# Attention value products issued for two slots at a time, with four probability buffers

## What was changed

`probs` gets four buffers where it had two. The value products of slots 0 and 1 are issued together in slot 2, those of 2 and 3 in slot 4, those of 4 and 5 in slot 6, and those of 6 and 7 in slot 0 of the next step. The output projection (`project_y`) goes from slot 4 to slot 5. Both halves of the value projection (`project_v`) go to slot 7, from slots 5 and 6. The ACT copy of the values goes to slot 7, behind the copy of the state; the DVE work behind the output projection moves by one slot.

```diff
-        probs = sb("probs", [P, 2, 4, S])
+        probs = sb("probs", [P, 4, 4, S])
...
-                                            v_sl[:, c.u, t, 4 * g + i, :], probs[:, j % 2, 2 * (i % 2) + i // 2, :],
+                                            v_sl[:, c.u, t, 4 * g + i, :], probs[:, j % 4, 2 * (i % 2) + i // 2, :],
...
+            def times_value_pair(c, j):
+
+                times_values(c, j)
+                times_values(c, j + 1)
...
                     if j == 0 and d:
-                        times_values(d, 7)
-                    if j > 0 and c:
-                        times_values(c, j - 1)
+                        times_value_pair(d, 6)
+                    if j in (2, 4, 6) and c:
+                        times_value_pair(c, j - 2)
...
                     if j == 4:
                         if b:
                             transpose_max(st, b, 0, "max0")
-                        if d:
-                            project_y(st, d)
-                    if j == 5 and b:
+                    if j == 5 and d:
+                        project_y(st, d)
+                    if j == 6 and e and st.base < LAST:
+                        transpose_state(st, e)
+                    if j == 7 and b:
                         project_v(st, b, 0)
-                    if j == 6:
-                        if e and st.base < LAST:
-                            transpose_state(st, e)
-                        if b:
-                            project_v(st, b, 1)
+                        project_v(st, b, 1)
...
-            times_values(last, 7)
+            times_value_pair(last, 6)
...
-                            if i == 0 and (c.base > 0 or j >= 2):
-                                act.wait_ge(pv_done, c.count(8, j - 1))
+                            if i == 0 and (c.base > 0 or j >= 4):
+                                act.wait_ge(pv_done, c.count(8, j - 3))
...
-                    if j == 6 and b:
-                        copy_values(b)
-                    if j == 7 and e and st.base < LAST:
-                        copy_state(e, misc[bank_of("x2_t")])
+                    if j == 7:
+                        if e and st.base < LAST:
+                            copy_state(e, misc[bank_of("x2_t")])
+                        if b:
+                            copy_values(b)
...
-                    if j == 5 and d:
+                    if j == 6 and d:
                         residual_sum(d)
-                    if j == 6 and d:
+                    if j == 7 and d:
                         output_statistics(d)
```

More of the change, by code:

```diff
@@ L1025, in step @@
                             act.wait_ge(st_ready, c.count(16, 2 * j + i + 1))
-                            if i == 0 and (c.base > 0 or j >= 2):
-                                act.wait_ge(pv_done, c.count(8, j - 1))
+                            if i == 0 and (c.base > 0 or j >= 4):
+                                act.wait_ge(pv_done, c.count(8, j - 3))
                             e_row = 1 - i
-                            nc.scalar.activation(probs[:, j % 2, 2 * e_row:2 * e_row + 2, :].rearrange("p i s -> p (i s)"),
+                            nc.scalar.activation(probs[:, j % 4, 2 * e_row:2 * e_row + 2, :].rearrange("p i s -> p (i s)"),
                                                  st_bank[e_row][:, :], ACT.Exp, scale=DK ** -0.5).then_inc(exp_done, 1)
```

## The computation

```python
# shapes: x, ctx (8, 256, 256); 16 heads, DK = 16
q, k, v = proj(layernorm(x), Wq, bq), proj(ctx, Wk, bk), proj(ctx, Wv, bv)
p_attn = softmax(einsum('bhqd,bhkd->bhqk', q, k) / sqrt(DK))
o = einsum('bhqk,bhkd->bhqd', p_attn, v)
x = x + tanh(g_xattn) * (merge_heads(o) @ Wo.T + bo)
# then, on layernorm(x): a four-layer network gives one coupling for each token,
# out = out + coupling * twist(out), three times over
x = x + tanh(g_ffn) * ffn(layernorm(x))
```

## Where the time went without the edit

| | before |
|---|---|
| median of 3 executions | 294.76 us (294.46 to 296.27) |
| profiled execution: time, span | 293.48 us, 291.6 us |
| TensorE (PE) busy | 250.4 us, 86% of the span |
| VectorE (DVE) busy | 194.3 us, 67% |
| ScalarE (ACT) busy | 169.2 us, 58% |
| GpSimd (POOL) busy | 115.7 us, 40% |
| mean granted TensorE clock | 0.939 |

### One profiled run, no edit

One profiled execution on the slowest core, in us unless ns is written; L12 is line 12 of the kernel. 1 busy time (PEld: TensorE's weight loads), 2 busy tenths in 40 slices (PEclk: granted clock), 3 DMA queues, 4 the chain that ended last, 5 costly groups with the idle time before them and its releaser, 6 DMA issues.

```text
span 291.6 us, 5597 instructions
## 1 busy us (share of the span) xinstructions
PE 250.4 (86%) x1916; PEld 169.3 (58%) x1916; DVE 194.3 (67%) x478; ACT 169.2 (58%) x364; POOL 115.7 (40%) x154
## 2 busy tenths in 40 slices
PE   2683569999999999999999999969869979999950
PEld 2572456656767667667677656536446855665520
DVE  7656757889797888787877883530320329797476
ACT  2261015766586586576667775645775465666692
POOL 8800710932264064154330510480191599950000
PEclk9998557999999999999999999969999999999995
DMA  5446732422503504303204200000000000000025
GB/s 159 131 143 223 233 84 76 134 88 81 206 15 113 183 25 144 131 8 126 94 4 147 74 4 2 3 2 0 2 0 2 0 0 0 1 2 1 0 83 208
DMA packets 24604, 21.41 MB, mean 73 GB/s; under 512 B 3793, under 2 KB 24529, under 8 KB 24561
## 3 DMA queue, kind: packets, MB, share of 16 engines
q1 hardware_dynamic: 23472, 20.39, 21.0%
q10 hardware_dynamic: 576, 0.52, 0.5%
q0 software_dynamic: 528, 0.14, 0.4%
HBM read 5.97 MB, written 2.10 MB: 28 GB/s over the span
## 4 chain that ended last, share of the span: by engine, by line
PE 76%; SPq 7%; DVE 5%; ACT 5%; issue 3%; DMA 3%; DVEq 1%; ACTq 0%
PE bank L559 17%; PE bank L649 11%; PE bank L589 10%; PE bank L692 9%; PE bank L721 8%; PE bank L553 6%; SPq L310 5%; PE bank L597 5%; PE bank L712 3%; PE bank L670 2%; PE bank L730 2%; DMA q_st<-max_t 2%; ACT probs L1029 1%; DVE k_lo L1270 1%; DVE x L1387 1%
## 5 line engine op out<-in xcount | busy, mean ns | idle before, releaser
L1206 DVE TENSOR_REDUCE neg_max<-bank 128x2 f32<-128x512 f32 x128 | 82.2, 684 | 30.7 <-PE bank L589 30.7
L1029 ACT ACTIVATE probs<-bank 128x512 f32<-128x512 f32 x128 | 69.9, 603 | 23.0 <-PE bank L597 22.9
L589 PE MATMUL bank<-k_st,q_st 63*128 63x256 f32 x256 | 49.1, 328 | 12.1 <-DVE neg_max L1206 8.1
L589 PEld LDWEIGHTS bank<-k_st,q_st 63*128 63x128 f32 x256 | 34.9, 201 | 28.1 <-issue 16.0
L597 PE MATMUL bank<-q_st,k_st 64*128 64x256 f32 x256 | 47.3, 316 | 2.2 <-ACT probs L1029 2.2
L649 PE MATMUL bank<-probs,v_sl 128*32 128x256 f32 x512 | 41.8, 398 | 0.6 <-ACT probs L1029 0.6
L597 PEld LDWEIGHTS bank<-q_st,k_st 64*128 64x128 f32 x256 | 33.4, 191 | 5.6 <-issue 3.0
L449 POOL TENSOR_TENSOR var_eps<-mean_var_all,eps 128x2 f32<-128x2 f32 x8 | 1.6, 196 | 85.5 <-DVE mean_var_all L1247 85.5
L721 PE MATMUL bank<-v_sl,w_sb 128*128 128x512 f32 x48 | 23.7, 616 | 1.9 <-ACT v_sl L947 1.4
L449 POOL TENSOR_TENSOR var_eps<-mean_var,eps 128x2 f32<-128x2 f32 x8 | 1.6, 195 | 49.8 <-DVE mean_var L1230 49.7
L495 POOL TENSOR_SCALAR xr<-x,mean_var_all,rstd_all 128x256 f32<-128x256 f32 x16 | 21.2, 1329 | 0.0
(11 more groups left out here) (188 smaller groups left out, 509.7 us busy)
## 6 DMA issues: line engine op xcount, KB each, us to landing
q_st<-q_hi SPq DMA_DIRECT2D x32, 128.0 KB, 2.1
k_st<-k_hi SPq DMA_DIRECT2D x32, 128.0 KB, 2.1
x_in<-in_x_dram SPq DMA_DIRECT2D x8, 256.0 KB, 2.9
c_in<-in_ctx_dram SPq DMA_DIRECT2D x8, 256.0 KB, 3.2
q_st<-q_lo SPq DMA_DIRECT2D x16, 128.0 KB, 2.1
k_st<-k_lo SPq DMA_DIRECT2D x16, 128.0 KB, 2.1
out_dram<-x SPq DMA_DIRECT2D x8, 256.0 KB, 2.2
q_st<-max_t SPq DMA_DIRECT2D x32, 8.0 KB
```

The costliest lines, as they stand in the source:

```text
L589: return nc.tensor.matmul(s1_bank[i][:, t * S:(t + 1) * S], q_st[b.ring][rows, j, t * P:(t + 1) * P], k_st[b.ring][rows, j, :], start=True ...
L1029: nc.scalar.activation(probs[:, j % 2, 2 * e_row:2 * e_row + 2, :].rearrange("p i s -> p (i s)"), st_bank[e_row][:, :], ACT.Exp, scale=DK ...
L1206: nc.vector.tensor_reduce(neg_max[:, j // 4, i, j % 4, :], s1_bank[i][:, :].rearrange("p (t s) -> p t s", t=TC), AX.X, ALU.max, negate=Tru ...
```

## Timing with the edit

Faster: a run takes 3.7% less time than it did.

The kernel after takes 285.1 us (median; 283.14 to 289.99), the kernel before 295.51 us beside it. The ratio is 0.9626, with a 95% interval of 0.9568 to 0.9685: about 11 us less by the ratio, 10.4 us by the medians and by the two profiled spans. The profiled execution of after took 283.14 us, with a span of 281.2 us and a mean granted clock of 0.954 (before: 291.6 us and 0.939).

The account below looks back on a forecast made before the run. TensorE was taken to bound the kernel; savings on paired value products and the slot seam, less shape changes and waits, net about 0.65 us a step, 4.5 us over some seven steps: 290.3 us, range 286.5 to 295 us.

Parts of the forecast that it names:

- over some seven steps in which TensorE is the limit: Full pipeline steps: a net gain of about 0.65 us each, over some seven steps, makes 4.5 us.
- A second block: Value products in pairs: behind a first block of the same shape, a second adds 0.3 us, saving 1.1 us a step.
- The direct change from scores to transposes: Odd slots: a new direct change from scores to transposes or projections costs 0.1 us each, 0.4 us a step.
- Waits of 0.3 us a step in the short slots 1 and 4: Slots 1 and 4, about 1.7 us long: DVE's maxima need 1.37 us in each, so waits cost 0.3 us a step.
- The passage from slot 7 to slot 0: Seam of slot 7 and slot 0: gains about 0.25 us more, because the value projection now fills slot 7.
- a late value copy that holds up the context transpose: ACT's value copy behind the state copy, plus pinched short slots, costs 0.4 us a step net: 298 us; slower chance 0.11.
- the stacking of the keys by DMA, named as a ceiling: Last keys before the next scores: 2.1 us to land leaves the first half about 1.4 us to spare, capping the gain.

Follow-up runs that it names:

- the kernel that differs from it in step 8 alone: The kernel after with the value projection back in slots 5 and 6 and its copy in slot 6, in step 8 only: 287.75 us, ratio to before 0.9757.

## Looking back

### Why the prediction was wrong

The direction was right and the size was not: 4.5 us were forecast (290.3 us), and about 11 us came (285.1 us).

The step that failed is the count, "over some seven steps in which TensorE is the limit". It priced the change in the full steps alone and put the last two steps of the pipeline, 8 and 9, in which fewer stages run, at nothing. Between the two traces the six full steps gave 4.39 us, close to the forecast; step 8 gave 1.83 us and step 9 another 4.05 us: 5.9 us that the prediction did not have, more than half of the 10.4 us between the traces.

**The main cause** has two parts. First, in the full steps, value products in pairs shorten a step from 20.55 to 19.84 us, but only together with both moves. The pairs alone left the step at 20.68 us and the kernel at 293.91 us (ratio 0.9976, interval 0.9933 to 1.0019); the moves alone left it at 20.75 us; the pairs with one of the two projections moved gave 20.66 and 20.63 us. The reason is in the trace of the pairs alone: a slot that loses its value block and has nothing but scores left takes 1.49 us as before, because the next scores wait 0.75 us for the two maxima on DVE. Pairs leave slot 7 bare in this way; the value projection fills it, but it comes from slots 5 and 6 and leaves slot 5 bare, where TensorE then waited 0.57 us; the output projection fills that one. Second, at the seam (the start of step 9), the DVE work behind the output projection (residual sum and statistics) runs one slot later. GpSimd waits for these statistics, and its addition to the residual input stands behind them in its list, so the addition starts after the subtraction on DVE and not across it: the subtraction pair takes 1.29 us, not 1.83 us, and the cast behind it 0.17 us, not 0.69 us. TensorE waits 0.87 us for the maxima instead of 2.21 us (DVE's two losses are 1.06 us of this), and its granted clock stays at 1.00 (2.4 GHz) where it fell to 0.50 (1.2 GHz) for 6 us. The same work, from the transpose of the maxima to the second block of products, takes 2.95 us instead of 5.10 us (6.11 us on the trace of before, less a value block of 1.01 us that now stands elsewhere); that block took 0.57 us at the full clock. Half the clock thus cost 2.6 us of step 9's 4.05 us. This was a long case: with the value projection alone moved to slot 7 in step 8 of the kernel before, the clock came back sooner (0.75 over the 6 us) and step 9 took 24.66 us, not 25.97 us.

Eight kernels were traced, once each: the two and six with parts of the change. All four with the output projection in slot 4 and the statistics in slot 6 lost the clock there (0.50 to 0.75 over 6 us), and all four with them in slots 5 and 7 kept it. The pairs are cleared of this, since both groups have kernels with and without them; so is the value projection, since moving it to slot 7 in step 8 of the kernel before left the wait at 2.33 us. The DVE work was not moved without the output projection, so which of the two is needed at the seam is argued from the overlap on the timeline, not run; nor did any run change GpSimd's addition alone.

The Trainium skill, "SBUF — State Buffer", section "Who interferes with whom", says that a DVE `tensor_tensor` with both inputs in SBUF contends with GpSimd's reads, and that the one issued later is blocked. The trace agrees for GpSimd's addition: in the kernel before it starts at 189.70 us, the second of the two subtractions at 189.75 us, and that one took 1.22 us where the first took 0.69 us. For GpSimd's normalization, which reads one large SBUF tensor and not two, the order does not decide. In the kernel after, its first half starts at 184.05 us, ahead of the second subtraction at 184.50 us, yet this one took 0.69 us and the normalization gave way (3.36 us for two where 2.43 us is usual). So the later statistics help because GpSimd's normalization and not its addition meets the subtraction; why the two differ is not shown.

The terms of the step, one by one:
- A second block was put at 0.3 us; it adds 0.43 us (a pair takes 1.00 us, a single block 0.57 us). So four pairs save 0.56 us a step, not 1.1 us.
- The direct change from scores to transposes was charged with 0.1 us in each odd slot. It costs nothing: in slot 1 the transposes follow the first scores after 0.67 us, as the value block did. The Trainium skill, "TensorEngine Tiling (Array Packing)", section "Key Properties", says that a change of tiling mode drains TensorE. The trace fits this for the way out of a value block, with weight loads idle for 0.41 us behind a single block and behind a pair, so that a pair pays it once for two blocks; between those scores and transposes no such idle time stands in the trace.
- Waits of 0.3 us a step in the short slots 1 and 4 did not come. Those slots take 1.69 and 1.88 us, and DVE, with 1.37 us of maxima in each, keeps up.
- The passage from slot 7 to slot 0 was put at 0.25 us; slot 0 gains some 0.16 us, as its second scores no longer wait.

The sum, 0.71 us a step against 0.65 us, came out right by luck, since these errors cancel. The prediction treated the moves as a help where slot 7 meets slot 0; the pairs brought nothing measurable without them.

The rival named in the prediction, a late value copy that holds up the context transpose, did not show: in slot 0 of the kernel after the context transposes follow the pair at once, 1.00 us after its start. Nor did the stacking of the keys by DMA, named as a ceiling, become a limit: the last keys are issued 3.82 us ahead of the next step's scores, and these follow the value projection without a wait.

Step 9 has a smaller part besides the clock. Near its end TensorE waits for exponentials: 0.70, 0.94 and 0.58 us before, 0.32, 0.26 and 0.57 us after, 1.07 us less, with the output projection now between the scores of slots 5 and 6.

### What to carry to other kernels

Work taken out of a slot is time saved only if that slot is not already set by another engine; list the slots with what each engine has to do in them, and move filler into those that become bare in the same change. Price the last steps of a pipeline on their own: there fewer stages run, one wait is longer, and a wait that costs TensorE its clock can cost more than its length (here 2.21 us of waiting and 2.6 us behind it). Two changes that measure little alone (ratios 0.9976 and 0.9929 here) may be worth 0.9626 together, so try them jointly before dropping either.

### What the runs showed of the hardware

A cast of 128x16 elements on DVE took 0.17 us while GpSimd's normalization was under way and 0.69 us while GpSimd added two SBUF tensors; the sum of the two losses on DVE, 1.06 us (0.54 us on the subtractions), stood in front of TensorE. In one execution of each kernel, the granted clock fell to half behind waits of 1.77 to 2.33 us at this seam and held behind waits of 0.83 to 1.30 us. And the time up to step 2 varied from 44.0 to 47.4 us between the profiled executions; the kernel after and the kernel that differs from it in step 8 alone had 44.24 and 47.44 us with the same work so far. Whole spans of single executions can thus be 3 us apart for reasons outside the change, and stretches between equal instructions are the better measure.
